# First slab's gate steps and term writes moved forward between projections; last slab's deferred work moved from its M and prep stages into the scatter wait and the inverse stage

### Which function is being tuned?

```python
# per core: x is [2048, 1024]; H = 16 heads of 64
def ffn(x):              # complex 512x512 weights from small factors
    xr, xi = split(x, 2, axis=-1)
    return concat([xr @ WR.T - xi @ WI.T + br, xr @ WI.T + xi @ WR.T + bi])
def attn(x):
    q, k, v = (causal_dwconv4(x @ W.T) for W in (Wq, Wk, Wv))
    g, beta = log_sigmoid(x @ Wg.T), sigmoid(x @ Wb.T)
    k, q = k / max(norm(k), 1e-12), q * 64 ** -0.5
    for t in range(T):   # per head
        Sk = S_k(S, k[t]);  S = exp(g[t]) * S + beta[t] * outer(k[t], v[t] - Sk)
        o[t] = q[t] @ S
    return o @ Wo.T
x = x + 0.5 * ffn(layernorm(x))
x = x + attn(layernorm(x))
x = x + 0.5 * ffn(layernorm(x))
```

### Which lines change?

In the first slab, the steps of the gates on TensorE come ahead of projections 10, 13 and 16 instead of 12, 17 and 21, and the VectorE and ScalarE steps that go with them come earlier too; the squares of the keys, which stood in one block after convolution 9, are spread over convolutions 5 to 8; the 12 term writes are issued amid the weight loads, behind the one for ring step 14, instead of behind all 24. In the last slab, of what is left over from the third slab, stage M keeps W0, W1 and T0, the prep and block inverses get W2 and F0, the wait for the scatter gets T1, W3, F1, T2 and F2, and the inverse stage gets T3 and F3. The middle slabs keep their lists.

```diff
+def by_slab(sl, middle, last):
+    return behind(sl, last if sl + 1 == NSLAB else middle)
@@ pe_slab
     for n in range(24):
-        if n == 12:
+        if n == 10:
             pe_key_norms(e, m, s, sl)
-        if n == 17:
+        if n == 13:
             pe_gate_terms(e, m, s, sl)
-        if n == 21:
+        if n == 16:
             pe_gate_columns(e, m, s, sl)
         pe_projection(e, m, s, sl, n)
@@ pe_m_products
-        pe_behind(e, m, s, behind(sl, ("W0a", "W0b", "W1a", "W1b", "T0 W2a", "W2b", "F0a", "F0b")[chl]))
+        pe_behind(e, m, s, by_slab(sl, ("W0a", "W0b", "W1a", "W1b", "T0 W2a", "W2b", "F0a", "F0b")[chl],
+                                   ("W0a", "", "W0b", "", "W1a", "W1b", "T0", "")[chl]))
@@ pe_prep
-        pe_behind(e, m, s, behind(sl, ("T1", "W3a", "W3b", "F1a", "F1b T2", "F2a", "F2b T3", "F3a F3b")[i]))
+        pe_behind(e, m, s, by_slab(
+            sl, ("T1", "W3a", "W3b", "F1a", "F1b T2", "F2a", "F2b T3", "F3a F3b")[i],
+            ("", "W2a", "W2b", "", "F0a", "", "F0b", "")[i]))
@@ pe_inverse
         if k < SLAB and sl + 1 < NSLAB:
             pe_projection(e, m, s, sl + 1, 4 + k)
+        elif k < 3:
+            pe_behind(e, m, s, behind(sl, ("T3", "F3a", "F3b")[k]))
@@ pe_invert
     if sl + 1 < NSLAB:
         for n in range(4):
             pe_projection(e, m, s, sl + 1, n)
+    else:
+        pe_behind(e, m, s, behind(sl, "T1 W3a W3b F1a F1b T2 F2a F2b"))
     pe_inverse(e, m, s, sl)
@@ dve_slab
-        if n == 12:
+        if n == 10:
             dve_key_norms(e, m, s, sl)
-        if n == 18:
+        if n == 13:
             dve_gate_splits(e, m, s, sl)
@@ dve_block_inverses
         if j in (1, 4, 7, 9, 12, 13):
-            dve_behind(e, m, s, behind(sl, {1: "F1a", 4: "F1b", 7: "F2a", 9: "F2b", 12: "F3a", 13: "F3b"}[j]))
+            dve_behind(e, m, s, by_slab(
+                sl, {1: "F1a", 4: "F1b", 7: "F2a", 9: "F2b", 12: "F3a", 13: "F3b"}[j],
+                {1: "", 4: "F0a", 7: "", 9: "F0b", 12: "", 13: ""}[j]))
@@ dve_invert
-        dve_behind(e, m, s, behind(sl, ("", "W3a", "W3b", "")[i]))
+        dve_behind(e, m, s, by_slab(sl, ("", "W3a", "W3b", "")[i], ("", "W2a", "W2b", "")[i]))
     dve_block_inverses(e, m, s, sl)
...
+    else:
+        dve_behind(e, m, s, behind(sl, "W3a W3b F1a F1b F2a F2b"))
     dve_inverse(e, m, s, sl)
@@ act_slab
+        if 5 <= n < 9:
+            act_square(e, m, s, sl, 2 * n - 10)
+            act_square(e, m, s, sl, 2 * n - 9)
         if n == 9:
-            for ct in range(8):
-                act_square(e, m, s, sl, ct)
             act_key_norms(e, m, s, sl)
-        if n == 18:
+        if n == 13:
             act_gate_factors(e, m, s, sl)
-        if n == 22:
+        if n == 17:
             act_gate_columns(e, m, s, sl)
@@ act_invert
     act_prep(e, m, s, sl)
     if sl + 1 < NSLAB:
         act_conv(e, m, s, sl + 1, 0)
+    else:
+        act_behind(e, m, s, behind(sl, "T1"))
     scatter(e, m, s, sl, 0, 1)
     if sl + 1 < NSLAB:
         for n in range(1, 4):
             act_conv(e, m, s, sl + 1, n)
+    else:
+        act_behind(e, m, s, behind(sl, "T2 N3"))
     act_inverse(e, m, s, sl)
@@ sp_slab
     for i in range(24):
         sp_ring_load(e, m, s, i + RING)
-    sp_terms(e, m, s, sl)
+        if i == 14:
+            sp_terms(e, m, s, sl)
     sp_rows(e, m, s, 0, 0, UCH, s.row[0])
...
```

More of the change, by code:

```diff
@@ L912, in dve_m_products @@
                          ).then_inc(s.mV, 1)
-        dve_behind(e, m, s, behind(sl, ("W0a", "W0b", "W1a", "W1b", "W2a", "W2b", "F0a", "F0b")[ch % SLAB]))
+        dve_behind(e, m, s, by_slab(sl, ("W0a", "W0b", "W1a", "W1b", "W2a", "W2b", "F0a", "F0b")[ch % SLAB],
+                                    ("W0a", "", "W0b", "", "W1a", "W1b", "", "")[ch % SLAB]))
 def dve_queries(e, m, s, ch):
@@ L987, in dve_inverse @@
             e.tensor_mul(gv(m.inv(ch, YB)), gv(m.pp[3]), m.col(ch, 2)).then_inc(s.iY, 1)
+        if sl + 1 == NSLAB and k in (2, 3):
+            dve_behind(e, m, s, behind(sl, ("F3a", "F3b")[k - 2]))
         if k <= SLAB:
@@ L1182, in act_m_products @@
                          ).then_inc(s.mA, 1)
-        act_behind(e, m, s, behind(sl, ("", "", "N0", "", "N1", "T0", "", "N2")[ch % SLAB]))
+        act_behind(e, m, s, by_slab(sl, ("", "", "N0", "", "N1", "T0", "", "N2")[ch % SLAB],
+                                    ("", "", "", "N0", "", "", "N1", "T0")[ch % SLAB]))
 def act_prep(e, m, s, sl):
@@ L1194, in act_prep @@
         e.activation(m.unit(m.vtm, ch), ps[:, 512:1024], AF.Copy).then_inc(s.rA, 1)
-        act_behind(e, m, s, behind(sl, ("", "T1", "", "N3", "T2", "", "T3", "")[ch % SLAB]))
+        act_behind(e, m, s, by_slab(sl, ("", "T1", "", "N3", "T2", "", "T3", "")[ch % SLAB],
+                                    ("", "", "", "", "", "N2", "", "")[ch % SLAB]))
 def act_invert(e, m, s, sl):
@@ L1229, in act_inverse @@
             act_conv(e, m, s, sl + 1, 4 + k)
+        elif k == 0:
+            act_behind(e, m, s, behind(sl, "T3"))
 def act_norm_behind(e, m, s, i):
@@ L1433, in pool_invert @@
     pool_off_blocks(e, m, s, sl, 1)
-    pool_behind(e, m, s, behind(sl, "N3"))
+    pool_behind(e, m, s, by_slab(sl, "N3", ""))
     if sl + 1 < NSLAB:
@@ L1439, in pool_invert @@
     pool_scaled_keys(e, m, s, sl, 1)
+    pool_behind(e, m, s, by_slab(sl, "", "N3"))
     if sl + 1 < NSLAB:
```

### What did one profiled run look like?

The page is one execution under the profiler, slowest core; times in us unless marked ns, Lnnn a source line. Parts: engine busy times, 40 slices in busy tenths (PEclk is TensorE's granted clock), DMA queues, the critical chain, the costliest instruction groups (busy, mean ns, idle before and its releaser), DMA issues.

```text
span 889.4 us, 25025 instructions; the slowest of 8 cores (878.8 to 889.4 us)
## 1 busy us (share of the span) xinstructions
PE 668.0 (75%) x9072; PEld 354.9 (40%) x9072; DVE 610.3 (69%) x977; ACT 383.8 (43%) x757; POOL 268.8 (30%) x329
## 2 busy tenths in 40 slices
PE   3777667764867788798596877976968779727786
PEld 3333333332424444354254443532544444315552
DVE  5566627794578857788697676786967777935453
ACT  2365644532404464374244632741536336404342
POOL 5566621021620121447010113470101135500231
PEclk9999979995567889899988988998879889867799
DMA  9499899732216153313356213134572121056001
GB/s 219 122 204 224 245 247 222 164 92 63 27 29 117 49 108 67 125 15 110 37 120 191 92 33 117 16 108 40 121 208 75 44 55 17 12 44 195 3 26 72
DMA packets 139287, 90.59 MB, mean 102 GB/s; under 512 B 109956, under 2 KB 114228, under 8 KB 138006
## 3 DMA queue, kind: packets, MB, share of 16 engines
q1 hardware_dynamic: 120480, 79.44, 33.2%
q0 software_dynamic: 1792, 9.03, 7.9%
q10 hardware_dynamic: 16896, 0.53, 1.3%
HBM read 74.33 MB, written 32.05 MB: 120 GB/s over the span
## 4 chain that ended last, share of the span: by engine, by line
PE 40%; DVE 21%; issue 14%; DMA 8%; ACT 6%; POOL 6%; SPq 3%; DVEq 1%; ACTq 0%; POOLq 0%
PE ps L477 11%; PE ps L682 7%; PE ps L421 4%; DVE xtmp L945 3%; POOL R L1328 3%; DMA wring<-scr_w 3%; DVE cacc L841 3%; PE ps L566 3%; DVE cacc L838 2%; PE ps L559 2%; DMA xy<-scr_t 2%; DVE xs L949 2%; POOL xln L1320 2%; SPq L1636 1%; DVE khat L926 1%
## 5 line engine op out<-in xcount | busy, mean ns | idle before, releaser
L477 PE MATMUL ps<-x2s,wring 128*128 128x512 bf16 x768 | 198.9, 410 | 22.4 <-DVE kq L844 10.2
L477 PEld LDWEIGHTS ps<-x2s,wring 128*128 128x128 bf16 x768 | 73.1, 103 | 120.8 <-issue 55.9
L1455 POOL TENSOR_TENSOR Sm<-Sm,cols 128x512 f32<-128x512 f32 x32 | 33.8, 1057 | 234.0 <-DVE Sm L1015 151.1
L1115 ACT ACTIVATE tails<-ps 128x3 f32<-128x3 f32 x96 | 16.6, 173 | 179.2 <-PE ps L477 137.9
L838 DVE SCALAR_TENSOR_TENSOR cacc<-ps,cconvw,cacc 128x510 f32<-128x510 f32 x96 | 71.3, 743 | 25.9 <-ACT tails L1115 18.4
L1328 POOL TENSOR_TENSOR R<-R,cfbias 128x1024 f32<-128x1024 f32 x32 | 68.3, 2135 | 57.3 <-ACT xln L1245 54.6
L1388 POOL COPY cacc<-edges 128x3 f32<-128x3 f32 x96 | 22.8, 250 | 190.8 <-DVE kq L844 175.0
L841 DVE SCALAR_TENSOR_TENSOR cacc<-ps,cconvw,cacc 128x511 f32<-128x511 f32 x96 | 72.0, 750 | 10.0
L421 PE MATMUL ps<-wR,xTt 128*128 128x512 bf16 x256 | 69.4, 395 | 9.3 <-DVE R L810 7.2
L1116 ACT ACTIVATE cacc<-ps,cconvb,cconvw 128x509 f32<-128x509 f32 x96 | 73.6, 772 | 0.3
L810 DVE SCALAR_TENSOR_TENSOR R<-ps,R 128x512 f32<-128x512 f32 x64 | 44.0, 689 | 39.3 <-PE ps L421 38.9
(11 more groups left out here) (132 smaller groups left out, 1317.5 us busy)
## 6 DMA issues: line engine op xcount, KB each, us to landing
wring<-scr_w SPq DMA_DIRECT2D x120, 256.0 KB, 3.9
R<-x SPq DMA_DIRECT2D x16, 512.0 KB, 11.4
scr_r<-R SPq DMA_DIRECT2D x16, 512.0 KB, 10.6
R<-scr_r SPq DMA_DIRECT2D x16, 512.0 KB, 6.7
out<-R SPq DMA_DIRECT2D x16, 512.0 KB, 5.9
scr_x2t<-x2b SPq DMA_DIRECT2D x3, 1024.0 KB, 13.3
x2s<-scr_x2t SPq DMA_DIRECT2D x3, 1024.0 KB, 5.7
scr_w<-wk POOLq DMA_DIRECT2D x4, 512.0 KB, 9.3
```

The source lines that it names most:

```text
L477: mm = e.matmul(m.pp[tile_bank(sl, n)], slot[:, j * 128:(j + 1) * 128], m.x2s[:, j * 512:(j + 1) * 512], start=(j == 0), stop=(j == 7))
```

### How fast was the old version?

| | |
|---|---|
| timed runs | 898.58 us (897.33 to 901.4) |
| profiled execution | 890.94 us, span 889.4 us on its slowest core |
| TensorE, VectorE busy | 668.0 us (75%), 610.3 us (69%) |
| ScalarE, GpSimd busy | 383.8 us (43%), 268.8 us (30%) |
| first slab: TensorE idle ahead of stage M | 14.5 us |
| last slab: TensorE idle ahead of the inverse stage | 14.9 us |
| mean granted clock of TensorE | 0.873 on this core, 0.867 to 0.880 over all |

### Faster or slower?

Change in run time: -0.7%.

The changed kernel takes 893.74 us (median of 10 runs, 889.21 to 915.21) against 897.88 us for the kernel before (10 runs); the ratio of the two is 0.993, with a 95% interval of 0.9902 to 0.9959. That is 6.3 us of 898 (3.7 to 8.8), where 884 us and 14.6 us were forecast, and the time lies just outside the range of 874 to 893 us. One of the ten, the one of 915.21 us, ran with a granted clock of 0.77 to 0.78 on one half of the cores, where all the others have 0.86 to 0.89, and is left out of the ratio. The executions that were profiled don't show this difference: the one of before took 890.94 us, 7 us less than its median, and the one of after 895.70 us.

The account below looks back on a forecast made before the run. Two stretches with nothing beside them set the end: first slab's last projection to its M, and last slab from M to its inverse stage. Gains 8 + 5 + 4 - 2 = 15 us gave 884 us, range 874 to 893.

Parts of the forecast that it names:

- the sign of the second: Last slab, from M to its inverse stage: a net gain of 7 us.
- First slab, 8 us forecast: Before first stage M: M then waits for the last convolution, starting near 204.5 us instead of 212.42; 8 us gained.
- the idling left ahead of M may still lower its clock: First slab, ahead of M: 6 us of idling left may still lower M's clock; no size given.
- Last slab's stage M, 5 us forecast: Last slab's M: four halves of W and F, 1.8 us each, leave with VectorE's adds; 5 us counted as gain.
- The prep, taken as unchanged: Last slab, way from M to the block inverses: the prediction gives it no term in its sum.
- a busier TensorE wins clock back: Ahead of the last slab's inverse stage: TensorE kept busy wins back in clock about the 4 us of added matmuls.
- The block inverses, 4 us forecast: Last slab's block inverses, 24.7 us against the first slab's 19.5: six adds become two, 4 us gained.
- The scatter wait, 2 us of loss forecast: Last slab's scatter wait: ScalarE issues scatter writes ahead of T2, so F2 may run 2 us past the scatter's landing.
- The inverse stage, taken as nil: Last slab's inverse stage: T3 and F3 add about 4 us of matmuls, won back by clock; net nil.
- the sum of 15 us: Whole kernel: 8 (first slab) + 5 (M) + 4 (block inverses) - 2 (scatter wait) = 15 us gained.

### Why was the prediction half right?

The main cause of the outcome: the change is two changes of opposite sign. With the first slab's part alone (gate steps and term writes earlier) the kernel takes 885.83 us where the kernel before takes 893.38 us, 0.84% less (0.5 to 1.2%); with the last slab's part alone (deferred work moved out of M and prep) it takes 898.92 us, 0.60% more (0.3 to 0.9%). Together they gave 0.70% less (0.4 to 1.0%). The prediction had the first part right and the sign of the second wrong.

**First slab, 8 us forecast: right.** The step was that stage M waits only for the rows of gate terms, that these can be written while VectorE convolves, and that the last convolution is the next limit. In the median of the cores, M's first matmul on TensorE started 7.7 us after the last convolution before and 0.4 us after it with the change, and with this part alone the end came 7.5 us earlier. VectorE's last convolution is what ends the wait now. The prediction allowed that the idling left ahead of M may still lower its clock: 7.8 us of it were left, the granted clock in the first slab's M was 0.50 (1.2 GHz) before and after, and this M took 15 us in both kernels.

**Last slab's stage M, 5 us forecast, nothing gained: this step failed.** The prediction took a stretch with TensorE busy 28.42 of 29 us as bound by TensorE's work, and subtracted the work that leaves. M took 24.1 us before and after, while TensorE's busy time in it fell from 23.5 to 18.7 us and VectorE's from 19.1 to 15.8 us. No engine was full any more, and waits took the place of the work. Two things were miscounted ahead of that. F0b stood behind the last product and was never in M's way; the chunk with F0a took 1.8 us from product to product, and an empty chunk at the low clock, with the four halves of W put behind chunks 0 to 3, took 1.9 us. So only two chunks, of about 3 us each, could shrink, by an estimated 2.4 us together. These are VectorE's last three products in the last slab's M of the kernel before, on its slowest core; the first distance, 3.0 us, is that of a half of W2, the second, 1.8 us, that of F0a:

```profile
741.51 1.28 DVE L909 TENSOR_TENSOR ma<-ex,ps 128x512 bf16<-128x512 f32 x2 [0.48 <-ACT ex L1181]
...
744.53 1.29 DVE L909 TENSOR_TENSOR ma<-ex,ps 128x512 bf16<-128x512 f32 x2
...
746.34 1.27 DVE L909 TENSOR_TENSOR ma<-ex,ps 128x512 bf16<-128x512 f32 x2
```

What the two chunks would have given went into waits. Two of these, with the layernorm ahead of one of them, in the changed kernel's M as a timeline of its slowest core:

```profile
726.80 0.69 DVE L1020 TENSOR_TENSOR R<-R,ps 128x512 f32<-128x512 f32 x1 [1.08 <-PE ps L692]
...
729.98 1.24 ACT L1273 ACTIVATE xln<-R,lncol 128x1024 bf16<-128x1024 f32 x1
...
730.40 3.01 PE L692 MATMUL ps<-wring,oT 128*128 128x512 bf16 x8
731.12 1.06 ACT L1201 ACTIVATE ex<-ps 128x512 f32<-128x512 f32 x2
...
731.80 1.29 DVE L921 TENSOR_TENSOR ma<-ex,ps 128x512 bf16<-128x512 f32 x2 [1.89 <-ACT ex L1201]
```

VectorE stands 1.08 us for a half of W whose sum comes ahead of the next product in its order; ScalarE finishes a layernorm before the next exponentials, and VectorE stands 1.89 us for them; and a half of W behind an idle stretch takes 3.01 us at a granted clock of 0.60, where at 1.00 it takes 1.90. With both layernorms and T0 moved out of it M took 22.2 us, 1.9 us less, and gave 1.3 us of that back in the prep. With the halves of W in a row and the empty chunks at the end M took 23.2 us, and 22.1 to 22.2 us on the two cores with the higher clock there. Neither alone gives the 5 us, and how the rest divides between the clock and the round trip through the engines was not separated.

**The prep, taken as unchanged, grew by 2.2 us.** The prediction said that a busier TensorE wins clock back; the TensorE with holes in M lost it. The granted clock on the way from M to the block inverses fell from 1.00 to 0.74, and the first half of W2 took 3.59 us at a clock of 0.50, where such a half takes 1.90 us at 1.00, with VectorE waiting for it:

```profile
747.34 3.59 PE L692 MATMUL ps<-wring,oT 128*128 128x512 bf16 x8
...
751.04 0.69 DVE L1020 TENSOR_TENSOR R<-R,ps 128x512 f32<-128x512 f32 x1 [2.84 <-PE ps L692]
```

With 24 matmuls of no use put into M's empty places the clock there was 0.86 and the stretch 11.9 us in place of 13.2, and on the two cores where it was 1.00 the stretch took 10.2 us. So the clock is the whole of this loss.

**The block inverses, 4 us forecast, 2.2 us gained.** The mechanism was right and the size was off. Four adds left VectorE's chain and each had held it 0.6 us, which makes 2.4 us; one of them, with the chain's next operation, in the kernel before:

```profile
771.13 0.68 DVE L810 SCALAR_TENSOR_TENSOR R<-ps,R 128x512 f32<-128x512 f32 x1
771.73 0.40 DVE L945 TENSOR_TENSOR xtmp<-sst,xs 128x240 f32<-128x240 bf16 x1
```

The rest of the difference to the first slab, from which the 4 us were read, has other sources than the deferred adds: on the slowest core before, the chain's own 30 operations took 17.3 us in the last slab and 14.3 us in the first.

**The scatter wait, 2 us of loss forecast, 1.7 us measured: right.** The forecast was that ScalarE issues scatter writes ahead of T2 and so holds F2 past the scatter's landing. It did, on the slowest core:

```profile
785.29 4.29 ACTq L1666 DMA_DIRECT2D xy<-scr_t  x8
...
789.74 1.02 ACT L1093 ACTIVATE xTt<-ps 128x1024 bf16<-128x1024 bf16 x1 [20.40 <-issue]
791.01 1.02 PE L426 MATMUL ps<-wR,xTt 128*128 128x512 bf16 x4 [2.67 <-ACT xTt L1093]
...
794.55 0.44 PE L623 MATMUL ps<-xy,ma 64*64 64x64 bf16 x16
```

TensorE waits 2.67 us for T2, and the inverse stage's first matmuls come right behind F2; in the kernel before they came after 14.91 us of idling that the scatter ended.

**The inverse stage, taken as nil, grew by 2.5 us: this step failed too.** T3 and F3 were to be paid by a higher clock. The clock did rise from 0.71 to 0.78, but the stage is a pipeline whose steps go round through TensorE, ScalarE and VectorE, and some 4 us of matmuls stand between its first steps. With F3 cut from 8 matmuls to 1 in each half, and its adds kept, the stage took 31.9 us as before the change. The size is uncertain by a microsecond or more: in the four other runs with F3 whole in that stage it grew by 1.0 to 1.9 us.

So the sum of 15 us should have read 7.5 + 0 - 2.2 + 2.2 - 1.7 - 2.5 - 0.5 (the rest of the span), 2.8 us by the stretches, where the time itself gave 6.3 us (3.7 to 8.8). The stretches come from one execution of each kernel; the 3.5 us between the two figures are not explained.

### What carries over to other kernels?

Before work is subtracted from a stretch, ask what paces it once the work is gone: where TensorE and VectorE were both nearly full, as in M, the next limit was the round trip through all engines, and it was close by. Waits in which nothing else is running, as the 14.5 us before the first M, were the safe gain here: find the next event that will end them and subtract. Work moved into a gap also leaves a gap where it was: the holes made in M were paid with a lower clock, 0.74 in place of 1.00, and a slow half of W in the next stage.

### What did the runs show of the hardware?

TensorE's clock turned useless work into shorter time in one stretch: 5.7 us of filler matmuls lengthened M by 0.7 us, shortened the next stretch by 1.3 us, and left the total as it was. That next stretch, with the same work in it, took 10.2 us at a granted clock of 1.00, 11.9 us at 0.86, 13.2 us at 0.74 and 16.0 us at 0.59.

VectorE's block inverses are slowed beside GpSimd by more than the deferred adds cost. In the changed kernel, on the slowest core, the 10 of the chain's 30 operations that overlap with GpSimd's took 10.3 us, where the shortest ones of the same shapes in that trace add up to 4.1 us; the other 20 took 6.3 us, against 6.2 us by the same count. The two adds that are left hold the chain 1.2 us, the six before held it 3.6 us, and the DMA share of this stretch is 0.00. A few of these rows:

```profile
762.62 2.12 POOL L1356 TENSOR_TENSOR R<-R,cfbias 128x1024 f32<-128x1024 f32 x1 [5.94 <-ACT xln L1273]
763.24 1.77 DVE L958 TENSOR_TENSOR xtmp<-sst,xs 128x240 f32<-128x240 bf16 x1
764.70 5.17 POOL L1442 TENSOR_TENSOR ma<-ma,cmoff 128x512 bf16<-128x512 bf16 x4
765.11 1.17 DVE L962 TENSOR_TENSOR xs<-xs,xtmp 128x240 f32<-128x240 f32 x1
...
774.96 0.41 DVE L962 TENSOR_TENSOR xs<-xs,xtmp 128x240 f32<-128x240 f32 x1
```

The same 128x240 subtraction takes 1.17 us while GpSimd works and 0.41 us once it has stopped (its last operation of this stretch ended at 774.6 us). The Trainium skill, "SBUF — State Buffer", section "Who interferes with whom", says that a VectorE instruction with two inputs in SBUF contends with a GpSimd instruction that reads SBUF, since the second input comes through a read port that both share; these rows agree, with a factor of 2.9. GpSimd was busy 12.9 us of the block inverses in the profiled core before and 12.0 us after, so the change left this as it was; taking GpSimd's work out of the stretch was not tried.
